# Sampling stage: which engine sums the 25 displaced samples, GpSimd 21 and TensorE 4 instead of 16 and 9

## The edit

The list of GpSimd's displacements was the first 16 numbers n with n mod 3 below 2: 0, 1, 3, 4, ... 21, 22; TensorE had 2, 5, 8, ... 23 and 24. Now GpSimd has every n except 6, 12, 18 and 24, which are TensorE's. The first of GpSimd's samples is written straight into the accumulator, so it does 20 adds instead of 15, and TensorE sums four samples instead of nine. Nothing else differs.

```diff
-POOL_SUMS = 16
...
-        POOL_SHIFTS = [n for n in range(len(SHIFTS)) if n % 3 < 2][:POOL_SUMS]
+        POOL_SHIFTS = [n for n in range(len(SHIFTS)) if n % 6 or not n]
         PE_SHIFTS = [n for n in range(len(SHIFTS)) if n not in POOL_SHIFTS]
```

## The program it belongs to

```python
def _L0_conv_ref(x, ...):              # x: 8 x 64 x 16 x 16, 8 heads of 8 channels, 9 taps
    v = einsum('oc,nchw->nohw', Wv, x)
    offsets = _conv2d(x, off_w, off_b)
    aw = sigmoid(_conv2d(x, attn_w, attn_b))
    ...
    sampled = corner(y0, x0, wy0 * wx0) + corner(y0, x1, wy0 * wx1) \
            + corner(y1, x0, wy1 * wx0) + corner(y1, x1, wy1 * wx1)
    head_out = einsum('nhckxy,nhkxy->nhcxy', sampled, awr)
    return einsum('oc,nchw->nohw', Wo, head_out.reshape(N, 64, 16, 16))
x = x + _L0_conv_ref(_ln_c(x), ...)
...                                    # layer 0 experts, layers 1 to 3
```

## Baseline

| what | before |
|---|---|
| time, median of 3 runs | 764.53 us (763.32 to 765.0) |
| profiled execution | 763.04 us, span 761.2 us |
| mean granted TensorE clock | 0.955 |
| sampling loop in the trace | 67.6 us (first row product) to 141.2 us (last addition) |
| samples summed by GpSimd / TensorE | 16 / 9 |

### Its profile

The page is one execution under the profiler, slowest core; times in us unless marked ns, Lnnn a source line. Parts: engine busy times, 40 slices in busy tenths (PEclk is TensorE's granted clock), DMA queues, the critical chain, the costliest instruction groups (busy, mean ns, idle before and its releaser), DMA issues.

```text
span 761.2 us, 11501 instructions
## 1 busy us (share of the span) xinstructions
PE 663.0 (87%) x4121; PEld 363.1 (48%) x4121; DVE 425.1 (56%) x709; ACT 279.8 (37%) x516; POOL 267.0 (35%) x204
## 2 busy tenths in 40 slices
PE   8973999889998889976579998999649688999996
PEld 4442888443334423333334434233313447888884
DVE  3025999343336443459989955333639464545452
ACT  1125500035661356546540004566270224454540
POOL 5000565210002310249939943000105225666641
PEclk9985999999999999999999999999969899999999
DMA  7465400104330054112000010523000338777734
GB/s 229 111 137 123 162 1 1 55 2 121 98 83 8 22 124 111 53 53 76 21 1 0 1 55 1 139 79 101 0 1 0 87 90 302 243 232 241 232 106 88
DMA packets 45396, 68.28 MB, mean 90 GB/s; under 512 B 12432, under 2 KB 33552, under 8 KB 45216
## 3 DMA queue, kind: packets, MB, share of 16 engines
q1 hardware_dynamic: 38688, 62.14, 28.6%
q0 software_dynamic: 2496, 3.84, 1.5%
q10 hardware_dynamic: 4160, 1.62, 0.9%
HBM read 58.79 MB, written 13.51 MB: 95 GB/s over the span
## 4 chain that ended last, share of the span: by engine, by line
PE 52%; DVE 24%; DMA 7%; issue 6%; POOL 6%; ACT 3%; SPq 1%; ACTq 1%; DVEq 0%; POOLq 0%
PE psall L932 11%; PE psall L938 10%; PE psall L1172 7%; DVE ARENA L1581 5%; DVE ARENA L1613 4%; PE psall L996 4%; PE psall L1194 4%; POOL RSTD L610 3%; POOL ARENA L669 2%; PE psall L1161 2%; DVE ARENA L1478 2%; PE psall L1011 2%; PE psall L1127 2%; PE psall L894 1%; DMA HWTT<-gate_scratch 1%
## 5 line engine op out<-in xcount | busy, mean ns | idle before, releaser
L610 POOL TENSOR_TENSOR RSTD<-VEPS,NEGHALF 128x8 f32<-128x8 f32 x16 | 26.0, 1644 | 210.5 <-DVE VEPS L1248 201.9
L718 ACT ACTIVATE GELT<-psall,B 128x512 f32<-128x512 f32 x96 | 58.4, 687 | 66.2 <-PE psall L932 66.2
L711 ACT ACTIVATE SQ<-psall 128x512 f32<-128x512 f32 x16 | 9.6, 597 | 183.4 <-PE psall L894 183.4
L932 PE MATMUL psall<-Z,EW 64*128 64x512 f32 x256 | 67.0, 642 | 0.6 <-ACT GELT L718 0.4
L1172 PE MATMUL psall<-ARENA 64*128 64x128 f32 x468 | 62.4, 280 | 2.0 <-DMA ARENA<-w_rows 1.2
L1689 DVE TENSOR_TENSOR ARENA<-ARENA,psall 128x512 f32<-128x512 f32 x39 | 26.8, 688 | 60.9 <-ACT ARENA L862 60.9
L880 PE MATMUL psall<-CST 128*128 128x512 f32 x124 | 59.9, 630 | 0.0
L1172 PEld LDWEIGHTS psall<-ARENA 64*128 64x128 f32 x468 | 55.0, 187 | 4.9 <-ACT ARENA L845 2.3
L669 POOL TENSOR_TENSOR ARENA<-ARENA 128x1024 f32<-128x1024 f32 x21 | 50.5, 2404 | 17.7 <-DVE ARENA L1613 16.4
L694 POOL DMA_INDIRECT GZ<-z_rows,ROWS x39 | 37.8, 970 | 52.9 <-PE psall L1161 28.2
L1613 DVE TENSOR_TENSOR ARENA<-ARENA,psall 128x1024 f32<-128x1024 f32 x48 | 54.4, 1208 | 3.2 <-ACT psall L796 3.2
(11 more groups left out here) (252 smaller groups left out, 1224.0 us busy)
## 6 DMA issues: line engine op xcount, KB each, us to landing
ARENA<-w_rows SPq DMA_DIRECT2D x39, 576.0 KB
HWTT<-gate_scratch SPq DMA_DIRECT2D x24, 256.0 KB, 3.9
XC<-gate_scratch SPq DMA_DIRECT2D x24, 256.0 KB, 4.1
EW<-in_experts SPq DMA_DIRECT2D x24, 128.5 KB, 3.6
w_rows<-in_swiglu SPq DMA_DIRECT2D x2, 1536.0 KB
z_rows<-ARENA SPq DMA_DIRECT2D x4, 512.0 KB, 5.4
ARENA<-v_scratch SPq DMA_DIRECT2D x32, 55.0 KB
conv_scratch<-ARENA SPq DMA_DIRECT2D x32, 54.0 KB
```

Source lines behind the costliest of these rows:

```text
L610: pool.tensor_tensor(RSTD[:, gs], VEPS[:, gs], NEGHALF[:, gs], ALU.pow).then_inc(S["ln_rstd"], 1)
L718: act.activation(GEL[u % 8], PS[u % 4][:], ACT.Gelu, bias=B1[:, bass.ds(i * 8 + (m * 16 + (u // 8) * 2 + chunk), 1)]).then_inc(S["gelu_don ...
L932: nc.tensor.matmul(PS[2 * chunk + hf][:], half(w1, hf)[:, chunk * P:(chunk + 1) * P], half(blk(Z, b), hf), start=True, stop=True).then_inc ...
```

## Forecast, written ahead of the run

VectorE was taken to limit the sampling loop, busy 13.47 of 13.50 us; GpSimd's late last add moved its end from 141.15 to 141.5 us, +0.35 us on 764.5, forecast as 764.8 us, range 763.5 to 766.4.

## Timing with the edit

Change in run time: +0.33%.

| what | before | after |
|---|---|---|
| time, median of 20 runs | 764.37 us (762.76 to 766.88) | 767.05 us (763.93 to 769.02) |
| ratio after to before | | 1.0033, 95% interval 1.0021 to 1.0044 |
| profiled execution, its span | 763.04 us, 761.2 us | 768.99 us, 767.1 us |
| mean granted TensorE clock of the trace | 0.955 | 0.940 |

The kernel became slower by 0.33%, 2.7 us. The difference is small beside the spread of single executions, so a single trace is read here for where and how, and the medians for how much.

A forecast was written before the change was run, and what follows sets the result against it.

The forecast's parts named there:

- The loop's own length: Sampling loop through its final additions: forecast to end at 141.5 instead of 141.15 us, +0.35 us.
- VectorE's pace unchanged: Steady part of the sampling loop: VectorE's products stay as they are, so the loop gains nothing there.
- its waits for TensorE at the end gone: End of the loop: VectorE's waits of 0.18 and 0.79 us before the last two samples, 0.97 us, go.
- five adds end to end: Loop's end: GpSimd's adds for samples 19 to 23, every 2.44 us, end at 140.0; final additions could start at 139.67 before.
- 140.05 + 1.48 against 141.15: Loop's end: GpSimd's last add ends at 140.05, plus 1.48 us of final additions, giving 141.5 us against 141.15 before.
- TensorE's slack: Sampling loop: five sample sums fewer would give TensorE slack of about a fifth.
- Everything behind the loop shifts by that.: Behind the loop: all that follows was taken to move by the loop's +0.35 us.
- a clock that falls inside the loop: Loop: TensorE idles, its clock halves, an amplitude sum takes 3.5 us, above VectorE's 2.7; +16 us, about 781 us.
- the clock had risen in the loop before any sample sum: Loop: argument against the falling clock and its +16 us, as the clock rose before any sample sum had run.

## Looking back

### Why the prediction was wrong

The prediction was 764.8 us, no difference that matters, with a range up to 766.4. Measured were 767.05 us, 0.33% more.

**The loop's own length was right, in part by luck.** The forecast had VectorE's pace unchanged, its waits for TensorE at the end gone, GpSimd as the last engine with five adds end to end, and +0.35 us (its own sum, 140.05 + 1.48 against 141.15, gives +0.38). Measured from the second row product to the end of the final additions, the loop grew from 60.19 to 60.50 us, +0.31 (60.47 in a second trace). Two small misses cancel in it: counted on the clock of the trace before, GpSimd's last add ended at 140.15 instead of 140.05 us, after VectorE had waited 0.31 us for a buffer of GpSimd's, and the two final additions took 1.28 instead of 1.48 us. TensorE's slack was forecast as about a fifth; from 93 to 141 us it was busy 43.78 of 48 us, so idle for about a tenth, where it had been busy 47.46. The final additions waited 2.44 us, for GpSimd:

```profile
139.31 1.28 DVE L1499 TENSOR_TENSOR ARENA<-ARENA,psall 128x512 f32<-128x512 f32 x2 [2.44 <-POOL ARENA L645]
```

**The step that failed: "Everything behind the loop shifts by that."** It took what follows the loop as a block that moves by 0.35 us. It is not: behind the loop TensorE runs ten fillers (matmuls that only keep it busy) of 0.88 us each, and they start when TensorE is done, while the combined rows (the accumulated samples, sent to DRAM and back, on which TensorE works next) come when the final additions are done and the transfers have passed. The change moved these two apart: counted from the second row product, the loop's end came 0.3 us later and the end of the fillers 0.6 us earlier (67.40 us behind it instead of 68.04), and there opened 1.34 us of idle time before the last sum. Up to the first matmuls on the combined rows TensorE thus idled 3.75 us instead of 1.56. Its granted clock then was 0.52 instead of 1.00 from 150 to 157 us, so that it worked almost throughout at its lower level, 1.2 GHz, and the stretch from the second pair of matmuls on the combined rows to the router's first matmul took 11.92 instead of 9.91 us, while the way from the loop's end to that pair was no longer than before (12.12 and 12.24 us). This is the main cause: TensorE's longer idle time at the loop's end and behind it, and the half clock after it, 2.0 us in the traces beside the loop's 0.3; the medians differ by 2.7 us. In a second trace of the changed kernel the same stretch had a clock of 0.55 and took 11.73 us.

**What shows it.** With the idle time at the end of the loop and behind it filled (one sum of zero times a constant, added on TensorE where sample 23 had been, and 12 instead of 10 fillers), and the 21 samples left on GpSimd, the kernel took 764.15 us, a ratio of 1.0002 (0.9982 to 1.0021) to the kernel before; the changed kernel on the same chip took 768.22 us, 1.0045 (1.0028 to 1.0062). GpSimd's last add is as late in both, so it is not the cause. Over 12 executions each the mean granted clock was 0.945 for the changed kernel and 0.949 for the filled one, and 0.949 for the kernel before over 29. The filled kernel's clock was 1.00 from 150 to 157 us, and its stretch to the router took 9.91 us. Busy time by engine and granted clock (third column from the end) of 150 to 157 us, first of the changed kernel:

```profile
150.00:157.00 7.00, 5.86 (x7) 1.98 (x8) 1.38 (x2) 0.47 (x1) 0.00 (x0) 0.52 0.09 27
```

and then of the filled one, in which TensorE got as far as the 16 small matmuls of the layer normalization in the same 7 us, so that 25 instead of 7 are counted:

```profile
150.00:157.00 7.00, 5.44 (x25) 3.06 (x24) 2.83 (x5) 2.28 (x3) 0.16 (x1) 1.00 0.09 24
```

Giving sample 23 back to TensorE also ended the slowdown: 762.98 us, 0.9989 (0.9966 to 1.0011). Either half of the filling alone left the question open: two more fillers took 765.77 us, 1.0017 (0.9997 to 1.0037), the zero sum 765.40 us, 1.0015 (0.9989 to 1.0040). The reverse, two fillers fewer in the kernel before, had the half clock in its trace and a median of 766.20 us, but an interval (0.9990 to 1.0032) that also allows no effect at all.

The Trainium skill, in "TensorE: Matmul & The Clock Gate", Part 1, says that a hardware monitor sets the clock "based on how busy the PE has been recently" and that it does not start anew with the kernel, so that one kernel meets it differently from run to run. The traces agree with the first but for one: four of eleven, of all the kernels tried, had a clock of 1.00 from 150 to 157 us, and TensorE had idled 0.73 to 2.16 us in them from its last sums to the first matmuls on the combined rows; six had 0.52 to 0.80 after 2.49 to 4.02 us of idle time. The exception is a kernel in which TensorE added zeros in place of all five sample sums taken from it, whose clock fell to 0.76 after 1.53 us. The four with the whole clock needed 9.91 or 9.92 us from the second pair to the router, the other seven 11.16 to 12.36 us. The second is not tested here; executions of the one changed kernel lay between 763.93 and 769.02 us, with mean granted clocks of 0.941 to 0.949 besides the traced one's 0.940, which fits it.

**The clock was seen as a risk, but in the wrong place and with the wrong argument.** The prediction priced a clock that falls inside the loop, +16 us, and set against it that the clock had risen in the loop before any sample sum. In the loop the clock stayed at 1.00 after the change, that part was right. But the argument said nothing of the wait behind the loop, where the kernel before already had 1.6 and 1.7 us of idle time, one before each pair of matmuls on the combined rows, and in its trace kept its clock.

**What stays open.** The loop and the stretch to the router hold 2.3 us, but the spans of the two traces differ by 5.9 us (761.2 and 767.1), more than the medians. The two traces also differ in further stretches at half clock later in the program: added up from the granted clock of each 7 us from 168 us on, an estimate, the time at half clock was about 42 us in the kernel before, 60 and 51 us in the two traces of the changed kernel, and 56 us in that of the filled one, whose traced execution took 767.99 us, the longest of its 12. They differ from execution to execution; whether the change causes some of them was not settled. What else decides whether the clock falls, when the idle time is as short as in the exception above, is open too. The slack in the loop's steady part may have a share: with only that filled the kernel took 765.96 us, 1.0026 (1.0006 to 1.0046), with a mean clock as before (0.949). Its loop was 0.7 us longer and was ended by TensorE, so that TensorE's idle time behind it shrank too (1.48 instead of 2.41 us before the combined rows), which makes it no clean test.

### What to carry to other kernels

Work taken off TensorE is not free when TensorE is not the limit: ask what it does between its last real work and the next data, and whether the fillers there are counted for the old end. After a change that frees TensorE, compare its busy time and granted clock in the stretches behind the change, not only in it; here two fillers and one dummy sum would have kept the time. When the change saves nothing on the limiting engine in its steady part, as here, there is little to win, and every side effect counts against it. What could be won lay at the loop's end: with 20 samples on GpSimd and sample 23 on TensorE the loop took 59.71 us, 0.5 less than before.

### What the runs showed of the hardware

GpSimd's add takes 2.36 us beside most of VectorE's work, but 3.35 us when it meets the row product, the only product in the loop with both operands in SBUF; the row product took 1.56 us where an add was still under way when it began, as at 120.54 us below, and 1.36 us where it began first, as at 93.58 us (the add that began 0.22 us behind it took 3.35 us too). The Trainium skill says in "SBUF — State Buffer", section "Who interferes with whom", that such a VectorE instruction contends with a GpSimd instruction that reads SBUF; the trace agrees, by these 1.0 and 0.2 us:

```profile
93.58 1.36 DVE L1472 TENSOR_TENSOR psall<-ARENA 128x1152 f32<-128x1152 f32 x1
...
118.52 2.36 POOL L645 TENSOR_TENSOR ARENA<-ARENA,Z 128x1024 f32<-128x1024 f32 x1
...
120.54 1.56 DVE L1472 TENSOR_TENSOR psall<-ARENA 128x1152 f32<-128x1152 f32 x1
120.96 3.35 POOL L645 TENSOR_TENSOR ARENA<-ARENA,XC 128x1024 f32<-128x1024 f32 x1
```

Not expected either was how little idle time went along with a fallen clock: in the changed kernel 1.34 us before the last sum, then 2.41 and 1.14 us before the two combined pairs; in the kernel before, whose clock held, 1.56 and 1.70 us before the pairs. With zeros added on TensorE in place of all five sample sums these waits were 1.53 and 1.70 us, and the clock fell to 0.76 all the same. These are single traces, one or two of each kernel.
